# Graph attention layer on eight cores: the sources' layer norm folded into weights, an exponential's scale and a 64-row product; projections on row halves; adjacency turned to bytes on ScalarE

## The chip, the cores and the metric

The kernel runs on the 8 cores of one Trainium2 chip. Each core computes 512 of the 4096 target rows and reads all 4096 source rows; there is no exchange between cores. The time is the device time of the slowest core in microseconds. In a core, TensorE (PE) multiplies, and its weight loads are shown apart (PEld); VectorE (DVE), ScalarE (ACT) and GpSimd (POOL) compute; SyncE (SP) issues every DMA of this kernel, in order.

## The reference

One layer of graph attention with a feed-forward part, in float32, with 4096 sources and targets, D = 512, 8 heads of 64:

```python
hs = layer_norm(x, ln1_scale, ln1_bias)            # sources
ht = layer_norm(h_target, ln1_scale, ln1_bias)     # targets
hs = where(smask, hs, 0.0); ht = where(tmask, ht, 0.0)
q = (ht @ Wq + bq).reshape(T, H, HD) / sqrt(HD)
k = (hs @ Wk + bk).reshape(S, H, HD)
v = (hs @ Wv + bv).reshape(S, H, HD)
logits = where(adj != 0, einsum('thd,shd->hts', q, k), -1e30)
ctx = einsum('hts,shd->thd', softmax(logits), v).reshape(T, D)
ht = layer_norm(ht + where(tmask, ctx @ Wo + bo, 0.0), ln2_scale, ln2_bias)
ht = where(tmask, ht, 0.0)
out = layernorm(x + ht + gelu(ht @ W1) @ W2)
```

## The kernel before

**Tiling.** The sources go through in 8 chunks of 512 (NC = 8), each of 4 tiles of 128 (QT = 4). Heads go in 4 pairs (PAIRS = 4). A unit u is one source tile against one head pair and all 512 targets: 16 units make a chunk, 128 units the attention. Products of projections and scores keep float32's accuracy from three products of hi and lo parts in fp32r (`x = hi + lo`), so each 128-deep step is three matmuls.

**A source tile's way.** SP loads the 128x512 tile into `z`. DVE takes its moments (L629, L634, L636), POOL its inverse deviation (L429), DVE two small factors (L646, L649), ACT normalises (L500), POOL multiplies by ln1_scale (L434), DVE adds ln1_bias (L657). PE transposes it through the identity (L966, four products, "T"), ACT copies the hi part out of PSUM (L510), DVE the lo part (L676). From the transposed chunk PE makes K for one head pair ("K", 12 products of all 128 rows) and V for one source tile ("V", 12 more), both at L986. ACT takes a finished K (L513, with its bias) or V (L518), DVE the lo part of K (L682).

**A unit.** PE makes the scores (L1001, `scores`): six matmuls of 64 rows, two at a time, one head in the lower and one in the upper 64 rows of the array, three such pairs. ACT takes the exponential of both heads at once (L573; L577 is one head alone), with a shift found once per head pair (`first_shift`, L692 to L696) and the scale 1/8. DVE multiplies by the adjacency as bytes (L703) and adds to the sums for the denominators (L720). PE multiplies with V (L1012, `products`): four float32 matmuls per unit pair and head, each of 64 columns and recorded as two, two at a time side by side in columns. The adjacency comes as int32, 2 tiles at a time, and DVE turns it into bytes (L686).

**The order around it.** PE's order is written out: for each even u, scores(u), the projection planned for units u and u+1 (12 products of all 128 rows), a T or another small task, scores(u+1), and then the products of the two units before. `plan` says which task stands where; a chunk's 16 units hold the 4 K and 4 V tasks and the 4 T tasks of chunks ahead. The score banks hold one unit, so scores(u+1) waits for the exponential of u. `prob` has four buffers, so the exponential of u waits for the products and the addition of u-4. ACT, DVE, POOL and SP each have their own list in the same order of u.

**The start and the end.** Ahead of unit 0, PE has the four T and four V tasks of chunk 0, the four transposes of the targets (TQ), Q for three head pairs and K for the first. After unit 127 come the output projection (L1053), the second norm, the feed-forward part (L1115 up, L1125 down) with weights split by ACT (L597) and POOL (L468), and the last norm. A second block holds the same work done carefully, and runs only where a guard finds numbers out of range; it is skipped here.

## Time and profile before

| | us |
|---|---|
| median of 3 runs | 645.12 (645.09 to 645.27) |
| the profiled execution | 645.63 |
| its span on the slowest core (core 3) | 643.8 |
| PE busy, of the span | 584.4 (91%) |
| DVE busy | 519.1 (81%) |
| ACT busy | 279.4 (43%) |
| POOL busy | 154.0 (24%) |
| DMA over the span | 32.79 MB read, 53 GB/s |

The spans of the eight cores lie between 640.4 and 643.8 us, with a mean granted clock of TensorE of 0.965 to 0.972. A busy PE is not PE at its peak: matmuls are pipelined and the records overlap, so the distance between two starts says more than the length of one. From PE's first scores of chunk 1 to those of chunk 6 the busy share is 100% or nearly, at the full clock; the rest is in the start, in chunk 0 and after chunk 6.

### The profile page before, as it was taken

The numbers are of one execution on the slowest core, as the hardware profiler recorded it, in microseconds if no ns is written. First come the engines' busy times: TensorE is split into PE (matmuls) and PEld (weight loads), VectorE is DVE, ScalarE is ACT, GpSimd is POOL, SyncE is SP. The second block draws the span as 40 slices with busy tenths as digits, with TensorE's granted clock in tenths as the row PEclk, the third lists the DMA queues.
The fourth block names the chain that finished last, engine by engine and source line by source line (L and its number), as shares of the span: only waits on it lengthen the run. The fifth ranks groups of instructions, "written<-read, shape, count | busy, mean of one in ns | idle before, by whom it ended". The sixth has DMA issues, their size and how long they took to land.

```text
span 643.8 us, 7923 instructions; the slowest of 8 cores (640.4 to 643.8 us)
## 1 busy us (share of the span) xinstructions
PE 584.4 (91%) x2829; PEld 360.3 (56%) x2829; DVE 519.1 (81%) x671; ACT 279.4 (43%) x357; POOL 154.0 (24%) x104
## 2 busy tenths in 40 slices
PE   1879698799899999999999999999999995999992
PEld 0657444455555655555655556555545454888872
DVE  4886978789999999999999999988897728334344
ACT  3533453354444454454454444544444431433320
POOL 1653301122123222232222232100000022544421
PEclk9869989999999999999999999999999897999997
DMA  7701212210110120020021001003004930000001
GB/s 196 263 1 33 65 34 60 71 34 17 53 47 17 27 82 23 17 82 17 18 66 50 18 17 65 1 2 98 1 1 144 332 112 1 2 0 1 1 0 70
DMA packets 15966, 34.42 MB, mean 53 GB/s; under 512 B 1456, under 2 KB 1456, under 8 KB 15920
## 3 DMA queue, kind: packets, MB, share of 16 engines
q1 hardware_dynamic: 15920, 33.85, 17.1%
q8 instruction: 24, 0.39, 0.3%
q14 instruction: 22, 0.18, 0.1%
HBM read 32.79 MB, written 1.05 MB: 53 GB/s over the span
## 4 chain that ended last, share of the span: by engine, by line
PE 75%; DVE 10%; issue 7%; ACT 3%; POOL 2%; DMA 1%; SPq 0%; POOLq 0%; DVEq 0%; ACTq 0%
PE w_ps L986 24%; PE acc_ps L1012 17%; PE s_ps L1001 16%; PE acc_ps L1115 6%; DVE prob L703 3%; PE s_ps L1125 2%; PE acc_ps L1125 2%; PE w_ps L966 2%; PE acc_ps L986 2%; DMA rows<-in_ln_bias 1%; PE w_ps L1026 1%; PE acc_ps L1053 1%; DVE stats L629 1%; ACT prob L573 1%; DVE ht L657 1%
## 5 line engine op out<-in xcount | busy, mean ns | idle before, releaser
L703 DVE TENSOR_TENSOR prob<-prob,edge 128x1024 f32<-128x1024 f32 x128 | 163.0, 1274 | 22.4 <-ACT prob L573 16.8
L573 ACT ACTIVATE prob<-s_ps,top 128x1024 f32<-128x1024 f32 x115 | 128.4, 1117 | 117.9 <-PE s_ps L1001 92.6
L720 DVE TENSOR_TENSOR sums<-sums,prob 128x1024 f32<-128x1024 f32 x120 | 148.9, 1241 | 4.2
L1001 PE MATMUL s_ps<-q,kst 64*128 64x512 f32 x768 | 124.9, 430 | 5.0 <-ACT prob L573 3.5
L1012 PE MATMUL acc_ps<-prob,v 128*64 128x512 f32 x512 | 126.8, 617 | 0.0
L429 POOL TENSOR_TENSOR rstd<-var_e,minus_half 128x1 f32<-128x1 f32 x44 | 46.5, 1058 | 297.6 <-DVE var_e L636 297.6
L1001 PEld LDWEIGHTS s_ps<-q,kst 64*128 64x128 f32 x768 | 62.9, 186 | 78.9 <-issue 41.5
L986 PE MATMUL w_ps<-zt,wkv 128*128 128x512 f32 x372 | 95.3, 404 | 0.7 <-DVE q L682 0.5
L986 PE MATMUL w_ps<-wkv,zt 128*128 128x512 f32 x336 | 84.7, 401 | 0.0
L986 PEld LDWEIGHTS w_ps<-zt,wkv 128*128 128x128 f32 x372 | 68.1, 190 | 25.0 <-issue 9.2
L468 POOL TENSOR_TENSOR w<-w_raw,w 128x1024 fp32r<-128x1024 f32 x16 | 38.2, 2393 | 155.6 <-ACT w L597 155.6
L986 PEld LDWEIGHTS w_ps<-wkv,zt 128*128 128x128 f32 x336 | 60.9, 188 | 22.0 <-issue 10.2
L1012 PEld LDWEIGHTS acc_ps<-prob,v 128*64 128x64 f32 x512 | 31.7, 139 | 61.9 <-issue 55.1
L914 DVE TENSOR_TENSOR q<-prob,q 128x512 fp32r<-128x512 f32 x16 | 28.1, 1759 | 47.3 <-ACT q L617 47.3
L434 POOL TENSOR_TENSOR z<-z,rows 128x512 f32<-128x512 f32 x30 | 56.2, 1877 | 11.4 <-ACT z L500 11.4
L1115 PE MATMUL acc_ps<-q,w 128*128 128x512 f32 (+1 forms) x216 | 48.1, 377 | 3.4 <-DVE q L676 3.4
L1115 PEld LDWEIGHTS acc_ps<-q,w 128*128 128x128 f32 x216 | 38.9, 199 | 10.6 <-DVE q L676 4.1
L513 ACT ACTIVATE kst<-w_ps,cols 128x512 fp32r<-128x512 f32 x31 | 21.4, 689 | 48.9 <-PE w_ps L986 48.9
L518 ACT COPY v<-w_ps 128x512 f32<-128x512 f32 x28 | 16.4, 587 | 47.9 <-PE w_ps L986 47.9
L597 ACT CAST w<-w_raw 128x1024 fp32r<-128x1024 f32 x16 | 16.7, 1048 | 42.8 <-PE s_ps L1125 41.6
L966 PE MATMUL w_ps<-ident,z 128*128 128x128 f32 x112 | 17.8, 283 | 16.7 <-DVE z L657 12.6
L500 ACT ACTIVATE z<-z,shift_m,rstd_m 128x512 f32<-128x512 f32 x32 | 25.8, 819 | 10.4 <-DVE shift_m L649 10.3
(111 smaller groups left out, 518.8 us busy)
## 6 DMA issues: line engine op xcount, KB each, us to landing
z<-in_x SPq DMA_DIRECT2D x32, 256.0 KB, 2.7
...
ht<-in_h_target SPq DMA_DIRECT2D x4, 256.0 KB, 9.0
...
```

Source lines behind the costliest of these rows:

```text
L429: pool.tensor_tensor(rstd[:, n % 2, tile], var_e[:, n % 2, tile], mem["minus_half"][:, tile], ALU.pow).then_inc(rstd_ok, 1)
L434: pool.tensor_tensor(rows[:, q], rows[:, q], scale1, ALU.mult).then_inc(z_scaled, 1)
L468: pool.tensor_tensor(w12[:, f % WR, 1], raw(f), w12[:, f % WR, 0].bitcast(F32), ALU.subtract).then_inc(f_lo_ok, 1)
L573: act.activation(prob[:, u % PR], s_ps[:], ACT.Exp, bias=top[:, 2, m:m + 1], scale=QSCALE).then_inc(exp_ok, 2)
L703: dve.tensor_tensor(prob[:, u % PR], prob[:, u % PR], edge[:, p % 2, j].unsqueeze(1).broadcast_to([P, 2, T]), ALU.mult).then_inc(prob_ok, 1)
L720: dve.tensor_tensor(sums[:, m], first, prob[:, u % PR], ALU.add).then_inc(added, 1)
L914: dve.tensor_tensor(g_lo[:, f % GR], g32[:, f % 2], g_hi[:, f % GR].bitcast(F32), ALU.subtract).then_inc(g_lo_ok, 1)
L966: last = pe.transpose(result[:, k * P:(k + 1) * P], rows[:, q, k * P:(k + 1) * P], ident[:])
L986: last = pe.matmul(result, x, y, start=(k == 0 and i == 0), stop=(k == KT - 1 and i == 2))
L1001: last = pe.matmul(s_ps[:, h], kst[rows, m, b, j * P:(j + 1) * P], q[rows, m], start=(i == 0), stop=(i == 2))
L1012: last = pe.matmul(acc_ps[rows, m], v_sb[:, p % 2, j, m * P + h * HD:m * P + (h + 1) * HD], prob[:, u % PR, h], start=((p, j) == (FIRST, 0 ...
L1115: last = pe.matmul(up_bank(f)[:, targets], w12[:, f % WR, b, cols], h2t[a][:, k, targets], start=(k == 0 and i == 0), stop=(k == KT - 1 an ...
```

## The change

The main block is written anew (`fast`, with its own plan and memory); the careful block stays and is now used as well where a node's mask is not one.

**Sources.** The host also gives x transposed (`xt`), which SP loads as 4x128 columns per tile in place of PE's transposing, and each tile of x is still loaded into `z` (two buffers) for its moments. The norm is not applied to the rows: K and V are made from the raw x, with ln1_scale folded into Wk and Wv when these are split, and 1/deviation of a source goes into the exponential's scale (for K) and into ACT's copy of V. What is left of the norm, the mean, the deviation, ln1_bias and K's bias, is a product of 64 rows per K or V task (`rank_product`): sums over the weights' rows (`rank_sums`, once) against rows of -mean and deviation. The rows come from columns of statistics: SP writes these to DRAM (`cols_out`), reads them back turned into rows (`rows_in`, elements of 4 bytes) and copies them to three more places (`rows_again`).

**Projections.** From unit 0 on, K and V tasks go in twos (`project_both`): each 128-row step is cut in two halves of 64 rows, and while one task uses the upper rows the other uses the lower. A part is 24 matmuls of 64 rows; part 0 stands between scores(u) and scores(u+1), part 1 at the next even unit. No V task stands ahead of unit 0 any more, chunk 0 has 14 tasks in place of 9 and chunk 7 one in place of three.

**Adjacency.** ACT turns it into bytes in two passes (absolute value, sign) after the exponentials of units 9 and 13 of a chunk. POOL has one power of 128x4 per chunk in place of four small ones and four multiplications.

In the file the old block stays as it is for the careful run, so that the diff adds lines and takes hardly any away:

```diff
+        def edges(c, i):
+
+            sizes = adj[:].bitcast(F32)
+            act.wait_ge(adj_in, 16 * (2 * c + i + 1))
+            act.activation(sizes, adj[:], ACT.Abs).then_inc(sizes_ok, 1)
...
+            act.activation(edge[:, c % 2, 2 * i:2 * i + 2], sizes, ACT.Sign).then_inc(edge_ok, 1)
...
+            scale = x_scale[:, p % 3, j:j + 1]
...
+                act.activation(prob[:, u % PR], s_ps[:], ACT.Exp, bias=top[:, 3, m:m + 1], scale=scale).then_inc(exp_ok, 2)
...
+                act.activation(v_sb[:, c % 2, q], result, ACT.Copy, scale=x_rstd[:, c % 3, q:q + 1]).then_inc(act_took, 1)
...
+            act.copy(zt[c % 2][0][:, :, cols], xt[:, :, cols]).then_inc(x_hi_ok, 1)
...
+            dve.tensor_tensor(lo[:, :, cols], xt[:, :, cols], hi[:, :, cols].bitcast(F32), ALU.subtract).then_inc(x_lo_ok, 1)
...
+        def project_both(both, part):
...
+            for k in range(KT):
+                for i, (a, b) in enumerate(((0, 0), (1, 0), (0, 1))):
+                    for n, task in enumerate(both):
+                        x, y = product(task, (UPPER, LOWER)[(n + part) % 2], k, a, b)
+                        last = pe.matmul(task_bank(task), x, y, start=((part, k, i) == (0, 0, 0)), stop=False)
...
+            if part == 1:
+                for task in reversed(both):
...
+                    rank_product(task)
...
+        def rank_sums(i):
...
+            for k in range(KT):
+                last = pe.matmul(rank_ps[i], rank_cols[:, k], w_raw[:, k], start=(k == 0), stop=(k == KT - 1 and i == 1))
...
+        def rows_in(c):
...
+            sp.wait_ge(rank_dma, 80 * c + 16)
+            with nc.allow_non_contiguous_dma(reason="columns of statistics become rows"):
+                sp.dma_start(rank_raw[0:4].rearrange("r (q p) -> r q p", q=QT),
+                             scr_cols[c % 2].rearrange("p (r q) -> r q p", r=4)).then_inc(rank_dma, 16)
...
+        def rows_again(c):
+            sp.wait_ge(rank_dma, 80 * c + 32)
+            for at in (32, 64, 96):
+                sp.dma_start(rank_raw[at:at + 4], rank_raw[0:4]).then_inc(rank_dma, 16)
...
+        load_x(0, 0)
+        load_x(0, 1)
+        sp.wait_ge(ident_ok, 6)
+        sp.dma_start(bk_row, io["bk_row"]).then_inc(cols_in, 16)
+        load_x(0, 2)
+        load_x(0, 3)
+        for q in range(QT):
+            load_xt(0, q)
+        load_w(1)
...
+        rank_rows(0)
+        take(("K", 0, 0))
+        weights_hi("V", 0)
+        weights_hi("V", 1)
+        rank_hi_rows(1)
...
+        weights_lo(dve, "V", 1)
+        take(("K", 0, 0))
+        rank_lo_rows(1)
```

`load_x(0, 2)` waits until DVE has the moments of x's first tile, which stand in DVE's list behind the norm, the weights' split and the lo parts of the targets. The last two pieces are the ends of ACT's and of DVE's list for the start: DVE's lo part of the first K stands behind its half of Wv's split, and this behind ACT's copies of Wv.

PE in a steady chunk, before. The names are the products' outputs and operands: `s_ps` scores, `acc_ps<-prob,v` the products, `w_ps<-wkv,zt` or `zt,wkv` a V or K task, `w_ps<-ident,z` a source tile's transposing.

```order
153 L1001 MATMUL s_ps<-q,kst 128x512 x6
154 L1012 MATMUL acc_ps<-prob,v 64x512 x4
155 L1001 MATMUL s_ps<-q,kst 128x512 x6
156 L986 MATMUL w_ps<-zt,wkv 128x512 x12
157 L1001 MATMUL s_ps<-q,kst 128x512 x6
158 L1012 MATMUL acc_ps<-prob,v 64x512 x4
159 L1001 MATMUL s_ps<-q,kst 128x512 x6
160 L986 MATMUL w_ps<-wkv,zt 128x512 x12
161 L966 MATMUL w_ps<-ident,z 128x128 x4
162 L1001 MATMUL s_ps<-q,kst 128x512 x6
```

PE in a steady chunk, now: the end of a part 1 with its two 64-row products, and the start of the next part 0 (24 rows of L2158 stand in each part, the two tasks in turn).

```order
723 L2158 MATMUL f_w_ps<-f_zt,f_wkv 128x512
724 L2158 MATMUL f_w_ps<-f_wkv,f_zt 128x512
725 L2131 MATMUL f_w_ps<-f_rank_w,f_rank_x 128x512
726 L2131 MATMUL f_w_ps<-f_rank_x,f_rank_w 128x512
727 L2191 MATMUL f_s_ps<-f_q,f_kst 128x512 x6
728 L2202 MATMUL f_acc_ps<-f_prob,f_v 64x512 x4
729 L2191 MATMUL f_s_ps<-f_q,f_kst 128x512 x6
730 L2158 MATMUL f_w_ps<-f_zt,f_wkv 128x512
```

The transposes are gone from the row, a projection between two scores is now in matmuls of 64 rows as the scores are, and every second one ends in two rows of L2131.

ACT in a steady chunk, before: takes of K or V, the hi part of a transposed tile, the normalising, the exponentials.

```order
99 L513 ACTIVATE kst<-w_ps,cols 128x512
100 L573 ACTIVATE prob<-s_ps,top 128x1024 x2
101 L518 COPY v<-w_ps 128x512
102 L510 CAST zt<-w_ps 128x4x128
103 L500 ACTIVATE z<-z,shift_m,rstd_m 128x512
104 L573 ACTIVATE prob<-s_ps,top 128x1024 x2
```

ACT in a steady chunk, now: K and V together, the hi part from `xt`, the columns of statistics, and the two passes over the adjacency.

```order
106 L1685 CAST f_kst<-f_w_ps 128x512
107 L1691 ACTIVATE f_v<-f_w_ps,f_x_rstd 128x512
108 L1647 CAST f_zt<-f_xt 128x4x128
109 L1659 ACTIVATE f_x_cols<-f_x_mv 128x4
110 L1660 CAST f_x_cols<-f_x_std 128x4
111 L1745 ACTIVATE f_prob<-f_s_ps,f_top,f_x_scale 128x1024 x2
112 L1647 CAST f_zt<-f_xt 128x4x128
113 L1745 ACTIVATE f_prob<-f_s_ps,f_top,f_x_scale 128x1024
114 L1707 ACTIVATE f_adj<-f_adj 128x1024
115 L1711 ACTIVATE f_edge<-f_adj 128x1024
116 L1745 ACTIVATE f_prob<-f_s_ps,f_top,f_x_scale 128x1024
```

K and V now fall due at one moment ahead of one exponential, and two whole passes stand between the exponentials of units 9 and 10; no load of a table stands between them.

PE at the start, before (from the first instruction; `ht` are targets) and now.

```order
1 L966 MATMUL w_ps<-ident,z 128x128 x8
2 L986 MATMUL acc_ps<-wkv,zt 128x512 x12
3 L966 MATMUL acc_ps<-ident,z 128x128 x4
4 L986 MATMUL acc_ps<-wkv,zt 128x512 x12
5 L966 MATMUL acc_ps<-ident,z 128x128 x4
6 L986 MATMUL s_ps<-wkv,zt 128x512 x24
7 L966 MATMUL w_ps<-ident,ht 128x128 x8
8 L966 MATMUL acc_ps<-ident,ht 128x128 x8
```

```order
1 L2097 MATMUL f_acc_ps<-f_ident,f_ht 128x128 x16
2 L2140 MATMUL f_w_ps<-f_tq,f_wq 128x512 x36
3 L2175 MATMUL f_acc_ps<-f_sums,f_rows 128x512 x4
4 L2177 MATMUL f_acc_ps<-f_rows,f_edge 128x512
5 L2140 MATMUL f_w_ps<-f_tq,f_wq 128x512 x12
6 L2140 MATMUL f_w_ps<-f_zt,f_wkv 128x512 x12
7 L2131 MATMUL f_w_ps<-f_rank_x,f_rank_w 128x512
8 L2191 MATMUL f_s_ps<-f_q,f_kst 128x512 x6
9 L2175 MATMUL f_acc_ps<-f_v,f_rows 128x512 x4
10 L2158 MATMUL f_w_ps<-f_wkv,f_zt 128x512 x24
```

The targets come first, the V tasks stand behind the first scores, and the sums over the weights' rows (L2175, float32) stand once ahead of the last Q and once behind the first scores.

## Rows read from the trace of the kernel before

**Rows 1.** Stretches: start:end, length, busy PE, PEld, DVE, ACT, POOL, PEclk, DMA share, GB/s.

```profile
0.00:56.41 56.41, 34.81 (x129) 27.09 (x129) 40.21 (x78) 23.05 (x32) 25.57 (x28) 0.88 0.48 140
56.41:131.10 74.69, 61.12 (x291) 35.19 (x290) 60.11 (x89) 31.58 (x41) 14.01 (x11) 0.95 0.19 53
...
296.90:351.40 54.50, 54.50 (x274) 31.04 (x272) 53.26 (x66) 27.35 (x32) 13.00 (x8) 1.00 0.14 39
...
459.65:508.28 48.63, 45.82 (x266) 25.07 (x264) 40.28 (x39) 22.29 (x32) 0.00 (x0) 0.96 0.34 108
```

**Rows 2.** Timeline of PE in a steady chunk: start, length, instructions.

```profile
303.50 0.96 PE L1001 MATMUL s_ps<-q,kst 64*128 64x512 f32 x6
...
307.26 0.60 PE L966 MATMUL w_ps<-ident,z 128*128 128x128 f32 x4
307.78 0.96 PE L1001 MATMUL s_ps<-q,kst 64*128 64x512 f32 x6
308.68 1.94 PE L1012 MATMUL acc_ps<-prob,v 128*64 128x512 f32 x8
310.54 0.96 PE L1001 MATMUL s_ps<-q,kst 64*128 64x512 f32 x6
...
314.37 0.97 PE L1001 MATMUL s_ps<-q,kst 64*128 64x512 f32 x6
```

**Rows 3.** The same within one unit's scores: the matmuls running at three moments.

```profile
300.74 0.74 PE L1001 MATMUL s_ps<-q,kst 64*128 64x512 f32 x4
...
301.07 0.63 PE L1001 MATMUL s_ps<-q,kst 64*128 64x512 f32 x4
...
301.31 0.40 PE L1001 MATMUL s_ps<-q,kst 64*128 64x512 f32 x2
```

**Rows 4.** Timeline of PE's weight loads in the feed-forward part, of 128 rows.

```profile
609.07 2.68 PEld L1115 LDWEIGHTS acc_ps<-q,w 128*128 128x128 f32 x12
611.79 0.19 PEld L1125 LDWEIGHTS acc_ps<-w,q 128*128 128x128 f32 x1
```

**Rows 5.** Timeline of ACT in a steady chunk, from a finished V task.

```profile
307.45 0.59 ACT L518 COPY v<-w_ps 128x512 f32<-128x512 f32 x1 [1.72 <-PE w_ps L986]
307.94 0.59 ACT L510 CAST zt<-w_ps 128x512 fp32r<-128x512 f32 x1
...
309.13 1.11 ACT L573 ACTIVATE prob<-s_ps,top 128x1024 f32<-128x1024 f32 x1
```

**Rows 6.** ACT's groups by line and form at the start: busy us, mean ns | idle before.

```profile
L494 ACT CAST wq<-sums 128x1024 fp32r<-128x1024 f32 x2 | 2.1, 1056 | 0.0
```

**Rows 7.** DVE's groups by line and form in the steady chunk of rows 1.

```profile
L657 DVE SCALAR_TENSOR_TENSOR z<-rows,nm,z 128x512 f32<-128x512 f32 x4 | 3.0, 745 | 0.0
...
L676 DVE TENSOR_TENSOR zt<-w_ps,zt 128x512 fp32r<-128x512 f32 x4 | 2.7, 684 | 0.0
L686 DVE TENSOR_SCALAR edge<-adj 128x1024 uint8<-128x1024 int32 x2 | 1.8, 900 | 0.0
```

**Rows 8.** Timeline of POOL at the start.

```profile
31.09 2.56 POOL L481 TENSOR_TENSOR wq<-sums,wq 128x1024 fp32r<-128x1024 f32 x1 [1.27 <-ACT wq L494]
```

**Rows 9.** Timeline of DVE at the start.

```profile
10.76 0.69 DVE L665 TENSOR_TENSOR z<-z,rows 128x512 f32<-128x512 f32 x1 [3.19 <-DMA rows<-in_ln_bias]
...
31.42 2.78 DVE L657 SCALAR_TENSOR_TENSOR ht<-rows,nm,ht 128x512 f32<-128x512 f32 x1
```

**Rows 10.** Timeline of PE from the start into chunk 0.

```profile
42.96 5.26 PE L986 MATMUL acc_ps<-zt,wq 128*128 128x512 f32 x12 [1.45 <-ACT zt L510]
...
65.13 0.99 PE L1001 MATMUL s_ps<-q,kst 64*128 64x512 f32 x6
```

**Rows 11.** The page's DMA issues: KB each, us from issue to landing.

```profile
z<-in_x SPq DMA_DIRECT2D x32, 256.0 KB, 2.7
...
nm_i<-in_nodemask SPq DMA_DIRECT2D x1, 18.0 KB, 3.9
```

**Rows 12.** Timeline of PE in the last chunk.

```profile
468.65 0.97 PE L1001 MATMUL s_ps<-q,kst 64*128 64x512 f32 x6 [1.43 <-ACT prob L577]
```

More of the change, by code:

```diff
@@ L314, in source @@
         if n in (1, PERIODS + 1, PERIODS + 2):
-            ready = {1: [(s, 16) for s in ht_in]}.get(n, [(y_ok if n > PERIODS + 1 else h1_ok, q + 1) for q in range(QT)])
+            ready = {1: [(ht_in, 16 * QT)] * QT}.get(n, [(y_ok if n > PERIODS + 1 else h1_ok, q + 1) for q in range(QT)])
             return ht, ST, ready
@@ L347, in load_w @@
                 rows = io["W" + WEIGHTS[i].lower()].rearrange("(k p) n -> p k n", p=P)
-                sp.dma_start(split_w[i][1][:, parts].bitcast(F32), rows[:, parts]).then_inc(w_in[i][half], 16)
+                sp.dma_start(split_w[i][1][:, parts].bitcast(F32), rows[:, parts]).then_inc(w_in[i], 16)
         ht_rows = io["h_target"].rearrange("(q p) d -> q p d", p=P)
@@ L492, in weights_hi @@
             parts = W_HALF[half]
[L493 removed]
+            act.wait_ge(w_in[i], 16 * 2)
             act.copy(hi[:, parts], w_raw[:, parts].bitcast(F32)).then_inc(w_hi_ok, 1)
@@ L1147, in attempt, with fast_plan, put @@
     return {"sync": sync, "gpsimd": gpsimd, "scalar": scalar, "vector": vector, "tensor": tensor}
+HEAD_X = 2
+def fast_plan():
+    tasks, bank, fill, after = [], {}, {}, {}
+    def put(task, b):
+        tasks.append(task)
+        bank[task] = b
+    for q in range(QT):
+        put(("TQ", q), 2 + q)
+    for m in range(PAIRS - 1):
+        put(("Q", m), m % 2)
+    put(("Q", PAIRS - 1), 1)
+    put(("K", 0, 0), 0)
+    first = ((("V", 0, 0), ("V", 0, 1)), (("K", 0, 1), ("V", 0, 2)), (("K", 0, 2), ("V", 0, 3)), (),
+             (("K", 0, 3), ("V", 1, 0)), (("K", 1, 0), ("V", 1, 1)), (("K", 1, 1), ("V", 1, 2)), (("K", 1, 2), ("V", 1, 3)))
+    for pair, both in enumerate(first):
+        if both:
+            fill[2 * pair] = (both, (0, 1))
+    for p in range(1, NC - 1):
+        for m in range(PAIRS):
+            both = (("K", p, PAIRS - 1) if m == 0 else ("K", p + 1, m - 1), ("V", p + 1, m))
+            u = UNITS * p + QT * m
+            fill[u], fill[u + 2] = (both, (0,)), (both, (1,))
+    fill[UNITS * (NC - 1)] = ((("K", NC - 1, PAIRS - 1),), (0, 1))
+    for u in sorted(fill):
+        both, parts = fill[u]
+        if 1 in parts:
+            for i, task in enumerate(both):
+                put(task, i)
+    for at in (6, 8, 10, 12, 14):
+        u = UNITS * (NC - 1) + at
+        after[u] = ("D", (at - 6) // 4) if at % 4 == 2 else ("B", (at - 8) // 4)
+        put(after[u], 1)
+    for task in (("B", PAIRS - 2), ("D", PAIRS - 1), ("B", PAIRS - 1)):
+        put(task, 1)
+    for q in range(QT):
+        put(("H", q), q % 2)
+    return tasks, bank, fill, after
@@ L1176, in _ @@
                 engines["tensor"](pe)
-        with nc.Block() as block:
-            again = attempt(nc, io, scr, mem, careful=True)
+        with ExitStack() as second, nc.Block() as block:
+            again = attempt(nc, io, scr, regions(second, nc), careful=True)
             def if_out_of_range(eng, work):
```

969 lines of the change are left out of this document (956 added, 13 removed).

## Prediction

> **What bounds the kernel now.** The table of stretches comes first [rows 1]. In a steady chunk PE is busy 54.50 of 54.50 us at the full clock, with DVE right behind (53.26) and ACT at half (27.35): every row that PE loses there is time gained, up to DVE's pace. It is otherwise in three places: the start (56.41 us, PE 34.81), chunk 0 (74.69, PE 61.12) and chunk 7 (48.63, PE 45.82). There waits set the time. Then the timeline of PE in the steady chunk, of which the reader takes only the starts [rows 2]: scores to scores through a projection is 3.83 us (310.54 to 314.37), with a transposed tile 4.28 (303.50 to 307.78), and scores to scores through the products is 2.76 (307.78 to 310.54), of which the scores are 0.90 and the products 1.86. A chunk is four of each kind: 8 x 2.76 + 4 x 3.83 + 4 x 4.28 = 54.5.
>
> **Part 1, the transposes go.** Four tiles a chunk at 4.28 - 3.83 = 0.45: 1.8 us a chunk, all of it on the bound. What ACT and DVE did for them stays, from `xt` in place of PSUM.
>
> **Part 2, fewer changes of the array's form.** One unit's scores are three pairs of 64-row matmuls, starting at 300.74, 301.07 and 301.31 [rows 3], and the next form's matmul starts 0.90 behind the first: 0.33, 0.24, 0.33. Twelve products of 128 rows among their like take 2.72 us, 0.227 each [rows 4]; between scores they take 3.83 - 0.90 = 2.93. So a stay in one form costs some 0.2 us more than its matmuls, whatever its length. After the change scores, part and scores are one stay of 3 + 12 + 3 = 18 pairs in place of three stays. What a pair costs inside a long series of 64-row pairs no row shows. The nearest are 0.24 (the middle of three) and 0.227 (128 rows); above, the first pair's 0.33 bounds it, below, 0.227. I take 0.233, since the middle pair is of the same kind and its printed time is rounded to 0.01. Then 0.33 + 16 x 0.233 + 0.33 = 4.39 against 0.90 + 2.93 + 0.90 = 4.73: 0.34 less, 8 times a chunk, 2.7 us.
> The Trainium skill has the rule behind this (TensorEngine Tiling (Array Packing), Key Properties): a change of the tiling mode drains TensorE, a change of tile does not, and tiles work independently. The rows agree as to the stays; whether the second half of the rule holds for 24 matmuls in a row no run shows yet. By the rule the pairs would cost no more than 0.227, and the chunk 0.9 us less than by the row.
>
> **Part 3, the 64-row products.** A K and a V of one part 1 use different halves: one pair, 0.233, 4 times a chunk: 0.9 us more.
>
> **Part 4, ACT's order.** From a finished V task at 307.45 ACT is at its next copy 0.49 later [rows 5], and a 512-wide one from memory is half of 1056 ns [rows 6]. Now K (0.59), V (up to 0.1 more, as it takes a scale) and at units 6 and 10 a tile's hi part stand together: with 0.1 of overlap each, 0.49 + 0.58 + 0.46 = 1.53 behind the part's end, which lies 0.2 behind the start of scores(u+1). The exponential starts 1.73 behind these scores, ends at 2.85, and PE wants to go on at 2.76: 0.15 late, and 0.45 where the columns of statistics come too. Without the hi part it is hidden. 0.6 us a chunk. The two passes over the adjacency, 2.1 us by rows 6, stand behind the exponentials of units 9 and 13. Unit 10's then starts 0.4 late and has 2 us before PE needs it: nothing, with a part's 2.8 us as the cover; in chunk 7, where there is none, there is no adjacency left to turn.
>
> **Part 5, DVE and POOL.** DVE loses the bias (3.0), the adjacency (1.8) and some small factors (1 by estimate), and swaps 2.7 for 2.7 [rows 7]. POOL's multiplications go, and these held it up: a DVE operation of 0.75 took 2.78 while POOL's 2.56 ran [rows 8, 9]. I make it 47.5 us of 51.4, so that DVE stays the second. ACT comes to 29.5.
>
> **A steady chunk** is 54.5 - 1.8 - 2.7 + 0.9 + 0.6 = 51.5. Chunks 1 to 6 last 328.55 now (131.10 to 459.65), six times 54.5 and 1.6 more; six times 51.5 is 309.0: **-19.5**.
>
> **Chunk 7** has one K in place of three. Where no task stands between scores, PE waits 1.43 for the exponential, 0.96 + 1.43 = 2.39 [rows 12], so that a task taken away saves 3.83 - 2.39 = 1.44; at the second some 1 us more since another small task fills that wait: **-3.7**. The feed-forward part is unchanged; the second norm loses two small operations: -0.3.
>
> **The start and chunk 0.** Its end is at 131.10 now. I follow the new lists with the durations above. ln1_bias is waited for until 10.76 [rows 9]; now four target tiles are ahead of it, two x tiles less: 12. Eight row operations of 0.7, three moments (1.1 each by estimate, one row operation and two small ones), a split (1.2, with up to 2.6 of POOL's beside it) and four lo parts of 0.68: Q starts at 27, 16 earlier than 42.96 [rows 10]. This lead is lost again. The loads of x(0, 2), `xt` and Wk are issued only when DVE has its first moments of x behind all this, at 27 to 28. At 2.7 us a tile [rows 11] the last hi part is at 35, the columns at 36, their way through DRAM is 3 + 3 us and `rows_in` between them. It moves 2048 elements of 4 bytes. The nearest row is 128 pieces of 144 bytes in 3.9 us [rows 11]; if it were by the piece it would be some 16 times the part above the 2.7 of a load, 20 us, and if by the latency 3. I take 7, since pieces of one queue follow closely: K's first product ends at 51.
> The Trainium skill (DMA: Bandwidth & Descriptors, Rules for kernel authors) warns of just this access, strided in its last dimension: one descriptor per element. No run shows it yet; in the sum it is the 7.
> Behind it ACT splits Wv, DVE its lo part and only then K's: the first scores at 57 (56.41 now). Then the sums over Wv's rows, four float32 products of two records each at 1.86/4 = 0.46 [rows 2], 3.7 us or twice that at the low clock (a Q of 12 products took 5.26 there, not 2.72), whose rows and a DVE part stand ahead of the first maximum; the part 0, and so the second scores at 70 in place of 65.13 [rows 10]. From there to chunk 1: four parts more than now (some 5 tasks x 2.8 = 14) but the maximum of heads 2 to 4 is hidden under two parts, and less stalls: 66.5 against 65.97. Chunk 0 ends at 136.5: **+5.4**, from -3 (rows early, full clock) to +14.
>
> **Sum.** -19.5 - 3.7 - 0.3 + 5.4 = -18.1. The profiled execution has a span of 643.8 and took 645.63, 0.5 above the median; against the median of 645.12 the forecast is **627.0 us**, 2.8% less.
>
> **Rivals.** (a) *The pairs don't run at full pace in a long series.* 24 matmuls and 24 weight loads in 2.8 us are 58 ns an instruction; in the scores only the first 12 follow so. At 0.33 a pair, six chunks of 148 pairs and chunk 0's 175 are 0.10 x 1063 = 103 us more: 730. It decides from 18.1/1063 = 0.017, that is a pair of 0.250. For it: nothing in the rows but the first pair. Against it: the middle one. This is the case that ends slower. (b) *The statistics' rows come late.* In a steady chunk the columns are ready at unit 6 and ACT copies the rows after unit 13's exponential, 7 x 3.2 = 22 us later, 15 of them for `rows_in`. Should it take 20 with other loads ahead of it, ACT stands 5 us, of which PE feels some 3, in each of 7 chunks: 648, slower from 2.6 a chunk. For it: the small pieces and that SP issues all in order, with waits in between. Against it: 7 us as estimated. (c) *DVE takes over.* If its idle stretches between the later exponentials add 2 to 3 us to 47.5 plus overlaps, a chunk is 53: 636. For it: 53.26 of 54.50 busy now. Against: 4 us less work. (d) *The start costs nothing and a pair 0.227*: -5.4 and -5.3 beside the forecast, 616.
>
> **How the numbers follow.** Forecast 0.66, its own range 615 to 637, from 0.227 to 0.24 a pair (6 down, 7 up) and the start's ends; (d) is its lower end. (a) 0.10, (b) 0.08, (c) 0.12, and 0.04 for a start so long that the gain goes. The range is 612 to 642: it takes in (c) and leaves (a) and (b) out. Within 0.2%, about what a measurement of this kernel can tell from no change, lie the bounds of (b) and (c): 0.03. Faster 0.85, slower 0.12.
>
> **What would show it.** Scores to scores through a part: 3.5 us, and 3.7 with the 64-row products, in place of 3.83 and 4.28; a steady chunk of 51.5; a distance of 0.233 between pairs. The chain still on PE, with short waits for ACT's exponential only at units 7 and 11. First scores near 57, second near 70, chunk 1 from 136. It is wrong if PE's rows show gaps inside a part (a), if ACT waits long ahead of the copy of the rows (b), or if DVE is busy all through a chunk (c).

## The result and the profile after

| | before | after |
|---|---|---|
| median of 8 runs, us | 645.40 | 667.58 (665.67 to 669.02) |
| profiled execution / its span | 645.63 / 643.8 | 664.71 / 660.4 (core 7) |
| PE busy | 584.4 | 573.6 |
| DVE busy | 519.1 | 461.9 |
| ACT busy | 279.4 | 305.0 |

The changed kernel takes 1.0339 times as long, with a 95% interval of 1.0322 to 1.0356. The forecast of 627.0 us had the sign wrong. In some executions one die of the chip was disturbed (one of the eight of before here, at 688.3 us); the medians and ratios of the experiments are taken over the others.

The table of stretches of the kernel after answers to [rows 1]. The bounds are the first scores of each chunk; the columns are start and end, length, busy time (instructions) of each engine, granted clock, DMA share and GB/s:

```profile
0.00:63.86 63.86, 29.14 (x87) 19.96 (x88) 32.95 (x60) 20.18 (x32) 20.54 (x31) 0.90 0.64 161
63.86:149.90 86.04, 77.82 (x514) 49.96 (x514) 53.77 (x75) 39.44 (x53) 2.02 (x2) 0.93 0.28 57
149.90:214.30 64.40, 53.83 (x363) 32.41 (x361) 47.95 (x56) 30.94 (x37) 1.01 (x1) 0.93 0.31 67
214.30:270.30 56.00, 52.99 (x362) 32.61 (x360) 47.22 (x54) 30.37 (x36) 1.91 (x1) 0.96 0.25 58
270.30:324.30 54.00, 50.92 (x363) 32.03 (x362) 45.20 (x51) 30.38 (x36) 1.91 (x1) 1.00 0.26 60
324.30:376.80 52.50, 50.93 (x364) 32.16 (x362) 46.60 (x53) 30.38 (x36) 1.91 (x1) 1.00 0.26 61
376.80:428.70 51.90, 50.80 (x364) 31.89 (x362) 46.57 (x53) 30.39 (x36) 1.91 (x1) 1.00 0.15 33
428.70:479.20 50.50, 50.50 (x364) 32.15 (x362) 41.76 (x38) 27.37 (x28) 0.00 (x0) 1.00 0.09 32
479.20:524.90 45.70, 40.31 (x245) 20.84 (x243) 38.83 (x36) 23.82 (x34) 0.00 (x0) 0.96 0.55 184
```

The reader sees a staircase. Chunk 6 is one block of PE at 50.50 us, four less than before and one less than forecast. Chunk 1 takes 64.4, chunk 2 56.0, and the excess fades to nothing at chunk 6, the first in which no statistics have to come. The ledger against the kernel before, in us of the span:

| stretch | before | after | difference | forecast |
|---|---|---|---|---|
| to the first scores | 56.41 | 63.86 | +7.5 | +0.6 |
| chunk 0 | 74.69 | 86.04 | +11.4 | +4.8 |
| chunks 1 to 6 | 328.55 | 329.3 | +0.8 | -19.5 |
| chunk 7 and the tail | 184.1 | 181.2 | -3.0 | -4.0 |

Together +16.6, the difference of the spans. Another 2.5 us lie outside the span: 664.71 - 660.4 = 4.3 after, 1.8 before.

PE's timeline in chunk 6, which answers to [rows 2] and [rows 3] (start, length, engine, line, operation, tiles, shape, count), shows that the cheap part is as forecast:

```profile
428.68 0.96 PE L2191 MATMUL f_s_ps<-f_q,f_kst 64*128 64x512 f32 x6
429.48 0.39 PE L2158 MATMUL f_w_ps<-f_wkv,f_zt 64*128 64x512 f32 x1
...
431.98 0.39 PE L2158 MATMUL f_w_ps<-f_wkv,f_zt 64*128 64x512 f32 x1
...
432.21 0.84 PE L2191 MATMUL f_s_ps<-f_q,f_kst 64*128 64x512 f32 x6
432.98 1.94 PE L2202 MATMUL f_acc_ps<-f_prob,f_v 128*64 128x512 f32 x8
434.85 0.98 PE L2191 MATMUL f_s_ps<-f_q,f_kst 64*128 64x512 f32 x6
...
438.43 0.39 PE L2131 MATMUL f_w_ps<-f_rank_w,f_rank_x 64*128 64x512 f32 x1
438.65 0.84 PE L2191 MATMUL f_s_ps<-f_q,f_kst 64*128 64x512 f32 x6
```

Eleven pair distances from 429.48 to 431.98 make 2.50: 0.227 each, for a pair as for one 128-row product [rows 4]. Scores to scores through a part is 3.53 (forecast 3.5), with the 64-row products 438.65 - 434.85 = 3.80 (3.7), through the products of the units 2.64.

Within chunks 1 to 6 the statistics' way takes most of it back. ACT's timeline at the start of chunk 1:

```profile
148.67 0.69 ACT L1691 ACTIVATE f_v<-f_w_ps,f_x_rstd 128x512 f32<-128x512 f32 x1
159.15 0.62 ACT L1667 CAST f_rank_x<-f_rows 128x512 fp32r<-128x512 f32 x1 [9.79 <-DMA f_rows<-f_rows]
159.68 1.20 ACT L1745 ACTIVATE f_prob<-f_s_ps,f_top,f_x_scale 128x1024 f32<-128x1024 f32 x1
```

and SP's queue beside it (start and length of an issue):

```profile
143.85 0.34 SPq L1444 DMA_DIRECT2D scr_cols<-f_x_cols  x1
146.95 0.64 SPq L1453 DMA_DIRECT2D f_rows<-scr_cols  x1
155.98 1.85 SPq L1459 DMA_DIRECT2D f_rows<-f_rows  x3
```

The columns leave at 143.85, and the rows are whole at 159.1. Nine of these 15.3 us are `rows_in`, the 2048 elements of 4 bytes, from 146.95 until the copies may go at 155.98 (9.0 to 9.8 us in all eight chunks). ACT stands for it ahead of an exponential, and PE with it:

```profile
160.93 1.65 PE L2191 MATMUL f_s_ps<-f_q,f_kst 64*128 64x512 f32 x6 [7.28 <-ACT f_prob L1745]
162.50 2.76 PE L2202 MATMUL f_acc_ps<-f_prob,f_v 128*64 128x512 f32 x8
```

Its first scores-to-scores distance in chunk 1 is 11.01, not 3.53. Behind the wait the granted clock is at its lower level, 0.50 from 157.4 to 164.2, so that the products take 2.76 in place of 1.94 and the second distance is 4.27 in place of 2.65.

In chunks 1 to 5 the same transfer hurts in a second place, near unit 13. SP's queue and ACT in chunk 2:

```profile
246.44 0.64 SPq L1453 DMA_DIRECT2D f_rows<-scr_cols  x1
247.13 4.86 SPq L1427 DMA_DIRECT2D f_xt<-in_xt  x1
255.75 1.87 SPq L1459 DMA_DIRECT2D f_rows<-f_rows  x3
257.66 0.46 SPq L1432 DMA_DIRECT2D f_adj<-in_adj_t  x1
```

```profile
262.11 1.06 ACT L1707 ACTIVATE f_adj<-f_adj 128x1024 f32<-128x1024 int32 x1 [2.51 <-DMA f_adj<-in_adj_t]
263.21 1.06 ACT L1711 ACTIVATE f_edge<-f_adj 128x1024 uint8<-128x1024 f32 x1
264.17 0.60 ACT L1667 CAST f_rank_x<-f_rows 128x512 fp32r<-128x512 f32 x1
```

Here the rows are in time, but the adjacency's load stands behind their copies on SP's queue, and ACT waits 2.51 for it, ahead of an exponential. PE's scores 14 to 15 take 6.15, 5.87, 5.94, 4.43 and 3.92 in chunks 1 to 5, where chunk 6 has 3.80. The lower clock follows here too (0.50 from 212.0 to 215.4 and from 266.6 to 270.0): the distance behind them is 3.89 and 4.40 in chunks 1 and 2, in place of 2.65.

### The profile page after: what moved, and what is told of

The parts are those of the page before. It is cut to its first block, busy times and chain, and to the rows that moved or that the text cites. A ratio compares the mean times of both kernels' runs of the same rounds, so it can differ in the third digit from the quotient of the medians.

```text
span 660.4 us, 9291 instructions; the slowest of 8 cores (651.7 to 660.4 us)
## 1 busy us (share of the span) xinstructions
PE 573.6 (87%) x3527; PEld 371.9 (56%) x3527; DVE 461.9 (70%) x554; ACT 305.0 (46%) x394; POOL 75.4 (11%) x62
## 4 chain that ended last, share of the span: by engine, by line
PE 57%; DMA 12%; DVE 7%; ACT 6%; issue 4%; SPq 1%; ACTq 0%; POOLq 0%; POOL 0%; DVEq 0%
PE f_w_ps L2158 17%; PE f_acc_ps L2202 12%; PE f_s_ps L2191 11%; PE f_acc_ps L2305 7%; DMA f_rows<-scr_cols 7%; PE f_acc_ps L2315 3%; PE f_s_ps L2315 3%; ACT f_prob L1745 3%; DMA f_adj<-in_adj_t 2%; DVE f_prob L1900 2%; DMA scr_cols<-f_x_cols 2%; DVE f_sums L1921 2%; SPq L1459 1%; PE f_w_ps L2216 1%; PE f_acc_ps L2243 1%
## 5 line engine op out<-in xcount | busy, mean ns | idle before, releaser
L1900 DVE TENSOR_TENSOR f_prob<-f_prob,f_edge 128x1024 f32<-128x1024 f32 x128 | 156.3, 1221 | 74.3 <-ACT f_prob L1745 66.5
L1745 ACT ACTIVATE f_prob<-f_s_ps,f_top,f_x_scale 128x1024 f32<-128x1024 f32 x114 | 137.5, 1206 | 120.7 <-PE f_s_ps L2191 104.4
L2158 PE MATMUL f_w_ps<-f_wkv,f_zt 64*128 64x512 f32 x768 | 183.0, 392 | 0.0
L2158 PE MATMUL f_w_ps<-f_zt,f_wkv 64*128 64x512 f32 x720 | 176.9, 392 | 0.0
L2191 PE MATMUL f_s_ps<-f_q,f_kst 64*128 64x512 f32 x768 | 121.5, 419 | 37.6 <-ACT f_prob L1745 25.6
L1921 DVE TENSOR_TENSOR f_sums<-f_sums,f_prob 128x1024 f32<-128x1024 f32 x120 | 147.0, 1225 | 4.1
L2158 PEld LDWEIGHTS f_w_ps<-f_wkv,f_zt 64*128 64x128 f32 x768 | 138.7, 186 | 11.3 <-issue 0.8
L2158 PEld LDWEIGHTS f_w_ps<-f_zt,f_wkv 64*128 64x128 f32 x720 | 134.1, 187 | 16.7
L2202 PE MATMUL f_acc_ps<-f_prob,f_v 128*64 128x512 f32 x512 | 130.6, 633 | 0.0
L2191 PEld LDWEIGHTS f_s_ps<-f_q,f_kst 64*128 64x128 f32 x768 | 69.3, 188 | 104.1 <-ACT f_prob L1745 45.8
L2202 PEld LDWEIGHTS f_acc_ps<-f_prob,f_v 128*64 128x64 f32 x512 | 32.1, 140 | 62.1 <-issue 50.8
L1749 ACT ACTIVATE f_prob<-f_s_ps,f_top,f_x_scale 128x512 f32<-128x512 f32 x28 | 20.3, 774 | 16.6 <-PE f_s_ps L2191 16.6
```

What stands on the lines that cost most here:

```text
L1745: act.activation(prob[:, u % PR], s_ps[:], ACT.Exp, bias=top[:, 3, m:m + 1], scale=scale).then_inc(exp_ok, 2)
L1749: act.activation(prob[:, u % PR, h], s_ps[:, h], ACT.Exp, bias=top[:, 3, m:m + 1], scale=scale).then_inc(exp_ok, 1)
L1900: dve.tensor_tensor(prob[:, u % PR], prob[:, u % PR], edge[:, p % 2, j].unsqueeze(1).broadcast_to([P, 2, T]), ALU.mult).then_inc(prob_ok, 1)
L1921: dve.tensor_tensor(sums[:, m], first, prob[:, u % PR], ALU.add).then_inc(added, 1)
L2158: last = pe.matmul(task_bank(task), x, y, start=((part, k, i) == (0, 0, 0)), stop=False)
L2191: last = pe.matmul(s_ps[:, h], kst[rows, m, b, j * P:(j + 1) * P], q[rows, m], start=(i == 0), stop=(i == 2))
```

## Experiments

Each is an edit of the changed kernel or of the run named. Times are medians; the chunks' lengths and the distances were read from the starts of PE's scores. The edits are excerpts, cut at `...`. The kernel before, run beside each group of experiments, took 646.4 us (runs 1 to 4), 646.1 (5 to 8), 646.8 (9 and 10) and 646.6 (11 and 12), so that differences between the groups are good to about 1 us.

**1. The rows' way without 4-byte pieces.** DVE turns the 16 columns (padded to 32) in blocks of 32 x 32; the rest goes in larger pieces and straight to all four places.

```
+            for b in range(4):
+                sp.dma_start(scr_cols[c % 2][:, b], x_turn[32 * b:32 * b + 16]).then_inc(rank_dma, 16)
...
+            for at in (0, 32, 64, 96):
+                sp.dma_start(rank_raw[at:at + 4], scr_cols[c % 2].rearrange("(r q) b p -> r (q b p)", r=4)).then_inc(rank_dma, 16)
...
+            dve.transpose(x_turn[:], mem["x_cols"][:].rearrange("p i r q -> p (i r q)").bitcast(F32)).then_inc(x_cols_ok, 1)
```

> Changed kernel, but the columns of statistics are turned by DVE in blocks of 32 x 32, go out in pieces of 128 bytes and come back in pieces of 2 KB, straight to the four places. Theory A (the way of these rows through DRAM, some 16 us, sets the excess): chunk 1's first stall (PE 11.0 us from scores to scores) falls by about 9, and the stalls of 2.5 us around units 13 to 15 of chunks 1 to 5, which come from SP standing in front of the adjacency's load, go: 22 us less than the changed kernel's 667.6, about 646. Theory B (ACT simply has too much to do, the adjacency's two passes above all): only chunk 1's 9 us go, 658. Theory C (the excess sits in the start's order and the low clock there): within 3 us of 667.6.

Measured 646.8 us: 21 less, as theory A has it. Chunks 1 to 6 take 52.0, 51.7, 51.7, 51.7, 51.7 and 50.5. Its SP and ACT at the same place:

```profile
143.21 1.71 SPq L1447 DMA_DIRECT2D scr_cols<-f_x_turn  x4
147.65 1.65 SPq L1456 DMA_DIRECT2D f_rows<-scr_cols  x4
```

```profile
150.99 0.62 ACT L1668 CAST f_rank_x<-f_rows 128x512 fp32r<-128x512 f32 x1 [2.52 <-DMA f_rows<-scr_cols]
```

From 15.3 us the way has come to 7.8, and of ACT's wait of 2.52 hardly anything reaches PE: chunk 1's first distance is 3.75. The stalls at unit 14 are gone too, with ACT's work as it was, so B's share is small. The start is not touched (first scores at 63.76, 63.86 in the changed kernel), so part of the loss is C's, and the rows' way is not what sets the first scores.

**2. One load moved on SP's queue.** The pieces stay, only the order changes (in chunk 0 another half of the adjacency goes behind `rows_in`).

```
+            if p + 1 < NC:
+                load_adj(p + 1, 1)
             if p + 2 < NC:
                 rows_again(p + 2)
-            if p + 1 < NC:
-                load_adj(p + 1, 1)
```

> Changed kernel, with one load moved on SP's queue: the second half of the next adjacency tile goes ahead of the three copies of the rows (in chunk 0 the first half of the tile after it goes behind the statistics of chunk 2). Theory A, in the form that ACT's wait of up to 2.8 us for the adjacency is what its late issue costs: 2.4 us less in each of chunks 1 to 5 and 1 or 2 at chunk 1's start, about 654. Theory B (ACT's load): the passes still stand there, under 3 us less, 665. If the rows are late as well, the wait only moves from the adjacency to the rows after unit 13: 664.

Measured 656.4 us, in one run, which is theory A's 654 rather than the others' 664 and 665. Its chunks 2 to 5 take 51.8 each. ACT has the same passes in the same place, now without a wait:

```profile
252.63 1.21 ACT L1745 ACTIVATE f_prob<-f_s_ps,f_top,f_x_scale 128x1024 f32<-128x1024 f32 x1 [2.22 <-PE f_s_ps L2191]
253.74 1.05 ACT L1707 ACTIVATE f_adj<-f_adj 128x1024 f32<-128x1024 int32 x1
254.82 1.06 ACT L1711 ACTIVATE f_edge<-f_adj 128x1024 uint8<-128x1024 f32 x1
255.78 0.61 ACT L1667 CAST f_rank_x<-f_rows 128x512 fp32r<-128x512 f32 x1
```

Chunk 1 is still 60.1 long, with 9.90 at its head: that is the rows' own lateness.

**3. The adjacency on DVE in one pass.**

```
         def edges(c, i):
 
+            if c > 0:
+                return
...
+            if p < LAST and at in (9, 13):
+                i = (at - 9) // 4
+                dve.wait_ge(adj_in, 16 * (2 * (p + 1) + i + 1))
...
+                dve.tensor_scalar(edge[:, (p + 1) % 2, 2 * i:2 * i + 2], adj[:], 0, None, ALU.not_equal).then_inc(edge_ok, 1)
```

> Changed kernel, with the adjacency turned by DVE in one pass of 0.9 us from chunk 1 on, in place of two of 1.05 us by ACT (the same places, behind units 9 and 13). Theory A: the load is as late as before, and DVE stands for it instead of ACT, with the same products behind it: 663 to 668. Theory B (ACT's load): 2 x 2.1 us of ACT a chunk go, of which PE felt 2.5 us in five chunks: about 655.

Measured 658.1 us. By its number theory B is nearer, but the trace says otherwise: chunks 2 to 5 are 51.6 to 51.7, against 51.8 in run 2 where ACT keeps both passes. The passes' own time is worth some 0.1 us a chunk. DVE helps since it comes to the tile later than ACT would. ACT would ask for it right behind the exponential; DVE first has the mask that follows this exponential and an addition, comes 2.4 us after the start of the mask, and its row has no wait:

```profile
255.88 1.23 DVE L1900 TENSOR_TENSOR f_prob<-f_prob,f_edge 128x1024 f32<-128x1024 f32 x1 [0.38 <-ACT f_prob L1745]
...
258.29 0.69 DVE L1996 TENSOR_SCALAR f_edge<-f_adj 128x1024 uint8<-128x1024 int32 x1
```

My expectation under A, that DVE would stand in ACT's place, was wrong for that reason.

**4. The row halves undone.**

```
+            task = both[part]
             for k in range(KT):
                 for i, (a, b) in enumerate(((0, 0), (1, 0), (0, 1))):
-                    for n, task in enumerate(both):
-                        x, y = product(task, (UPPER, LOWER)[(n + part) % 2], k, a, b)
...
+                    x, y = product(task, slice(0, P), k, a, b)
```

> Changed kernel, with the projections' row halves undone: part 0 is one task in twelve products of 128 rows, part 1 the other, the two 64-row products as before. If the form's changes cost what the prediction took (0.34 us each of 8 parts a chunk), 2.7 us a chunk come back in chunk 6 (50.5 to 53.2) and less in those where stalls cover it: 8 to 16 us more than 667.6, about 680. If the halves are worth nothing in a full chunk: 667.

Measured 674.85 us, 7.3 more. Chunk 6, which has no stalls, goes from 50.50 to 53.81; its parts stand as before the change:

```profile
435.94 0.96 PE L2187 MATMUL f_s_ps<-f_q,f_kst 64*128 64x512 f32 x6
436.84 3.01 PE L2158 MATMUL f_w_ps<-f_zt,f_wkv 128*128 128x512 f32 x12
439.78 0.96 PE L2187 MATMUL f_s_ps<-f_q,f_kst 64*128 64x512 f32 x6
```

439.78 - 435.94 = 3.84 in place of 3.53. The halves are worth 3.3 us a chunk, more than the 2.7 forecast. In the changed kernel more than half of that is hidden behind the stalls: chunks 1 to 6 together are 8.9 us longer than without this edit, not 20. Another 2.3 us come back outside the span, where this kernel takes 2.0 us and the changed one 4.3.

**5. The start's loads in another order**, on run 1.

```
         load_x(0, 1)
+        for q in range(QT):
+            load_xt(0, q)
+        load_w(1)
         sp.wait_ge(ident_ok, 6)
```

ACT's and DVE's splits of these tiles move ahead of the later moments with them, and both engines take Q's first product ahead of the statistics.

> The kernel with the rows by blocks (646.8), with the start's loads in another order: the tiles of the transposed sources and Wk go ahead of the two source tiles that wait for DVE's first moments, and ACT and DVE split those tiles ahead of the later moments. Theory S1 (the start is late because SP stands 5 us and more for DVE's moments with these loads behind it): Q's third product 6 us earlier, K's first product near 46 in place of 51.7, but DVE's parts of Wv still stand ahead of K's lower part, so the first scores near 60 (63.8) and the whole 2 to 6 us less, 643. Theory S2 (the load of Wq and DVE's row operations set it): under 1 us.

Measured 637.6 us, 0.9859 (0.9836 to 0.9882) of the kernel before. First scores 56.7 in place of 63.8: S1, and stronger than expected (2 to 6 us, first scores near 60). What went is PE's wait ahead of Q's third product, 6.4 us in run 1: Q's 36 products now follow one another. The wait of 8.10 us ahead of the first scores stays. Of the 9.2 us the first scores show 7.1, and in the two profiled executions 1.1 more lie behind chunk 6; the remainder is within what separates groups of runs.

**6. K's lower part first**, on run 5: DVE takes it ahead of Wv's split and of three moments, and the sums over Wv's rows stand ahead of the first scores.

```
-        for q in range(QT):
+        moments_of_x(1, 0)
+        take(("K", 0, 0))
+        weights_lo(dve, "V", 1)
+        for q in range(1, QT):
             moments_of_x(1, q)
-        weights_lo(dve, "V", 1)
-        take(("K", 0, 0))
...
-            scores(u)
             if u == 0:
                 rank_sums(1)
+            scores(u)
```

> As the run before, and DVE takes the lower part of K's first product ahead of Wv's and of three moments, while the sums over Wv's rows go ahead of the first scores, where PE stood 8.1 us. Theory S1: first scores near 54, second near 66, some 10 us less than 646.8: 636 to 638. If DVE's split of Wv next to POOL's is what the first part waits for anyway: second scores near 72, 642.

Measured 634.6 us (0.9823, 0.9786 to 0.9860), the first scores at 50.2 and the second at 66.1: the wait of 8.10 us is gone. Of 6.5 us at the first scores 4.8 reach the second and about 3 the end.

**7. ACT's hi parts at odd units**, on run 1. The columns of statistics move too, from unit 6 to 7 on ACT and from 7 to 8 on DVE.

```
-        return [(p + 2, (at - 4) // 2)] if p + 2 < NC and 4 <= at < 12 and at % 2 == 0 else []
+        return [(p + 2, (3, 5, 7, 11).index(at))] if p + 2 < NC and at in (3, 5, 7, 11) else []
```

> The kernel with the rows by blocks, with ACT's hi parts of source tiles moved from units 4, 6, 8 and 10 to 3, 5, 7 and 11, and the columns from unit 6 to 7 (DVE's from 7 to 8). Theory (ACT's order behind a finished part sets the two small stalls, scores 7 to 8 at 3.35 and 11 to 12 at 3.17 against 2.65): both go, 1.2 us in each of chunks 1 to 5, a chunk of 50.5 in place of 51.7: 6 us less than 646.8, 641. If the adjacency's passes at units 9 and 13 are behind them: no change.

Measured 642.8 us (0.9944, 0.9922 to 0.9966). Chunks 2 to 5 come from 51.7 to 50.6, chunk 1 stays at 51.9, with distances of 4.40 at scores 6 to 7 and 4.20 at 12 to 13 in place of 4.11 and 3.49: 4.4 us in four chunks, where 6 in five were expected. The cause is shown, the size was too large.

**8. Runs 5, 6 and 7 together.**

> The three last edits together, on the rows by blocks. If they add: 10 + 6 us less than 646.8, 631, and 2.2% faster than the kernel before. If the start's gain only moves the wait to chunk 0's maxima: 636.

Measured 630.8 us, 0.9756 (0.9726 to 0.9786): they add, 16.0 us less than run 1 where the three by themselves make 16.2.

**9. Two moves in chunk 0**, on run 8: three moments behind the first unit, and the adjacency's passes behind the second exponential.

```
-            if u == 0:
+            if u == 1:
                 edges(0, 1)
...
-            for c, q in moment_tiles(u):
+            for c, q in moment_tiles(u) if u else [(1, 1), (1, 2), (1, 3)]:
                 moments_of_x(c, q)
```

> The three edits together (631.2), and two moves in chunk 0: DVE takes the last three moments of chunk 1 behind the first unit, not ahead of the first maximum, and ACT turns the second half of the first adjacency tile behind the second exponential, not ahead of it. Theory (these two stand on the path): first to second scores 11 us in place of 15.7, second to third 3.4 in place of 5.5, and with less of PE's low clock behind it some 7 us less, 624. If the low clock comes whatever the waits are: 628. If Wv's split by DVE (4.0 us beside POOL's) holds the first part anyway: 629.

Measured 634.0 us (0.9806, 0.9780 to 0.9832): 3 us slower than run 8 and 10 behind the 624 expected, a miss. On core 7 the second scores come 10.1 behind the first and the third 3.5 behind them, as expected, but the fourth 9.8 behind the third. SP's queue and ACT on the same core, 7:

```profile
46.75 16.50 SPq L1424 DMA_DIRECT2D f_z<-in_x  x2
...
64.31 0.50 SPq L1434 DMA_DIRECT2D f_adj<-in_adj_t  x1
```

```profile
71.46 1.06 ACT L1708 ACTIVATE f_adj<-f_adj 128x1024 f32<-128x1024 int32 x1 [5.92 <-DMA f_adj<-in_adj_t]
```

The loads of z wait until the moved moments have emptied their buffers, and the adjacency stands behind them: the same mistake as in the change.

**10. The same pieces, then copies.** As run 1, but back to one place and copied from there, to part the pieces from the number of steps.

```
+            sp.dma_start(rank_raw[0:4], scr_cols[c % 2].rearrange("(r q) b p -> r (q b p)", r=4)).then_inc(rank_dma, 16)
...
             for at in (32, 64, 96):
                 sp.dma_start(rank_raw[at:at + 4], rank_raw[0:4]).then_inc(rank_dma, 16)
```

> The changed kernel with the columns turned by DVE in blocks as in the first run, but come back to one place and copied from there to the other three, as the changed kernel does: the pieces of 4 bytes alone are gone, the third step of the way stays. Theory A1 (the 4-byte elements are what is slow, some 6 of the 9.5 us between the load of the rows and their copies): within 2 us of the first run, 648, with a first stall in chunk 1 of 5 to 6 us. Theory A2 (the number of steps counts as much, each 3 us with SP standing in between): half of the gain, 656.

Measured 650.4 us, 1.0062 (1.0039 to 1.0085) of the kernel before. The second step now takes 1.5 us (147.35 to 148.85 below) in place of 9.0, with 8 DMA packets in that time in place of 2052:

```profile
147.35 0.25 SPq L1455 DMA_DIRECT2D f_rows<-scr_cols  x1
148.85 2.29 SPq L1460 DMA_DIRECT2D f_rows<-f_rows  x3
```

So of run 1's 21 us some 17 belong to the 4-byte elements and 3.6 to the third step (chunk 1 is 55.8 long, its first distance 5.93): A1, with a remainder a little larger than expected. The step out to DRAM changed with the pieces, from one issue and 3.1 us (143.85 to 146.95) to four issues and 4.9 (142.45 to 147.35), so that the 17 us are what is left of the elements' price when this is paid.

**11. That load ahead of them**, on run 9.

```
+        load_adj(0, 1)
         load_x(1, 2)
         load_x(1, 3)
         load_xt(1, 2)
         load_xt(1, 3)
-        load_adj(0, 1)
```

> The run with the first units moved (634.0), and on SP's queue the second half of the first adjacency tile ahead of the two source tiles that wait for DVE's moments, which had put it 5.9 us late. Theory (the two moves were right, and the load behind the moved moments ate them): first to second scores stay near 10, the third distance falls from 9.8 to 11.2 to about 6, chunk 0 from 84 to 89 us down to 80: 626 to 628. If something else is late there, such as the tile's own transfer beside the others: 631, as all three edits without the moves.

Measured 627.9 us, 0.9711 (0.9691 to 0.9731) of the kernel before: the fastest version here. On its eight cores chunk 0 takes 79.0 to 82.0 us and chunk 1 51.9 to 52.7, where run 9 has 83.8 to 89.3 in chunk 0.

```profile
52.40:133.00 80.60, 70.61 (x509) 46.01 (x508) 60.30 (x85) 39.31 (x53) 5.86 (x4) 0.98 0.26 73
133.00:185.10 52.10, 50.95 (x362) 31.06 (x360) 46.76 (x56) 30.75 (x37) 1.91 (x1) 1.00 0.28 83
```

**12. The row halves undone there**, where nothing stalls, by the diff of run 4.

> The kernel of the run before with the projections' row halves undone, as in the fourth run. In the changed kernel undoing them cost 7.3 us of the 3.3 a chunk that the last full chunk showed, since stalls took the rest. Without stalls all of it should show: 3.3 in each of chunks 1 to 6 and some 2 in chunk 0, 20 to 22 us more than that kernel, about 648. If the halves were worth only what the fourth run said: 634.

Measured 643.7 us, 15.8 more where 20 to 22 were expected, and 0.9954 (0.9942 to 0.9967) of the kernel before. Chunks 2 to 6 are 53.8 each against 50.4 to 50.6, so that in a chunk the mechanism shows at nearly its full size, 3.2 us, once the stalls are gone. By its span the kernel is 18.2 us longer (641.9 against 623.7); 2.4 come back outside the span, which the expectation had left out.

## Why the prediction was wrong

Against the forecast's own terms the profiled execution lost 20.3 us in chunks 1 to 6, 6.9 ahead of the first scores, 6.6 in chunk 0, 1.0 behind chunk 6 and 2.5 outside the span. It was also 2.9 us faster than the median, which makes up most of the remaining distance to 40.6.

**Part 1 and part 2, transposes and changes of form: right, the second too small.** A full chunk is 50.5 us; the forecast without ACT's 0.6 was 50.9. Undoing the halves (run 4) costs 3.3 us a chunk, where the prediction had 2.7. The prediction took 0.233 for a pair; the trace has 0.227, the lower bound. The prediction had this figure from the Trainium skill's rule that a change of mode drains TensorE and a change of tile does not (TensorEngine Tiling (Array Packing), Key Properties), and the trace agrees with it over 24 matmuls in a row. Rival (a), a pair that slows in a long series, is out.

**Part 3, the 64-row products: right,** 4 x (3.80 - 3.53) = 1.1 a chunk, forecast 0.9.

**Part 4, ACT's order: the place right, the size half.** The stalls are at scores 7 to 8 (3.35) and 11 to 12 (3.17) against 2.65: 1.2 us a chunk, forecast 0.6. Run 7 shows their cause. That the two passes over the adjacency cost nothing failed: their own time is nearly nothing (run 3 against run 2), but a pass waits for a load, and the prediction never asked when SP would issue that load.

**Part 5: right.** DVE has 45.2 to 47.2 us in chunks 2 to 5 (forecast 47.5), ACT 30.4 (29.5). Rival (c) is out.

**The steady chunk: the step that failed.** The sum took 51.5 us six times. There are 26.3 us of stalls above 6 x 50.5: 9.1 at the head of chunk 1, where the rows come late; 11.1 in the two distances at unit 14 of chunks 1 to 5 and the first of chunk 2, where the adjacency does; 6.1 from part 4. Some 5 us of the first two are not the waits themselves but the lower clock behind them (the second distance of chunk 1, those behind unit 14 of chunks 1 and 2, the first of chunk 2): PE is busy 53.83 and 52.99 us in chunks 1 and 2, 50.8 to 50.9 in chunks 3 to 5. Rival (b) named the cause, at a chance of 0.08, but as a matter of `rows_in` against 15 us of lead in a steady chunk. There the rows are in time. They are late for chunk 2 alone, whose columns leave at 143.85 while ACT wants the rows at 149.4, behind chunk 0's last unit; run 1 takes this stall away. The prediction counted the lead in the middle of the loop and not at its edge. The rest of the price, the adjacency behind the copies, was in no rival; run 2 takes this one away.

**The way of the rows: put in the wrong place.** The 7 us for `rows_in`, with 3 to 20 as bounds, were in the sum at the start alone. The step took 9.0 to 9.8 and the whole way 15.3; at the start it cost at most 0.6, and between the chunks, where the sum had nothing for it, it cost the stalls above. The Trainium skill's warning (DMA: Bandwidth & Descriptors, Rules for kernel authors) of one descriptor per element was quoted there. The trace agrees: while `rows_in` of chunk 2 ran, from 146.9 to 156.0, the DMA engines moved 2052 packets for its 2048 elements. Runs 1 and 10 show these elements to be the larger part of the loss: some 17 of 21 us.

**The start: 6.9 us short at the first scores, by another path than the forecast's.** Q started at 25.2 (27). The forecast had K's first product *end* at 51, held up by the rows. It started at 51.8 and ended at 54.7, and it was not the rows that held it, so that the nearness of the two numbers is luck:

```profile
38.61 5.49 PE L2140 MATMUL f_w_ps<-f_tq,f_wq 128*128 128x512 f32 x12 [4.97 <-DVE f_q L1880]
55.26 0.50 PE L2131 MATMUL f_w_ps<-f_rank_x,f_rank_w 64*128 64x512 f32 x1 [0.61 <-ACT f_rank_x L1667]
63.86 1.65 PE L2191 MATMUL f_s_ps<-f_q,f_kst 64*128 64x512 f32 x6 [8.10 <-DVE f_kst L1877]
```

PE stood 4.97 us ahead of Q's third product. DVE took its share of the first Q only behind the moments and the lo parts of `xt`, whose loads SP issued at 25.73. The sums over Wk's rows, for which the forecast had no term, took PE 5 us more ahead of the last Q. The rank product, which needs the rows, waited 0.61 us. With the short way of run 1 the first scores stay where they are, and with the loads moved (run 5) they come 7.1 us earlier.

The second wait, 8.10 us, comes from DVE's list, where K's lower part stands behind four moments of chunk 1 and Wv's split:

```profile
59.06 0.69 DVE L1830 BATCH_NORM_STATS2 f_x_stats<-f_z 128x6 f32<-128x512 f32 x1 [3.99 <-DMA f_z<-in_x]
61.10 2.11 DVE L1623 SCALAR_TENSOR_TENSOR f_wkv<-f_v,f_cols,f_wkv 128x512 fp32r<-128x512 f32 x2
63.13 0.68 DVE L1877 TENSOR_TENSOR f_kst<-f_w_ps,f_kst 128x512 fp32r<-128x512 f32 x1
```

DVE waits 3.99 us here for x(1, 2). Its load is not late because of the rows' copies: `z` has two buffers, and the load goes out at 54.07, when DVE is done with the moments of x(1, 0) at 54.04. In run 1, where the copies are out of the way, it goes out at 53.97:

```profile
53.97 1.15 SPq L1424 DMA_DIRECT2D f_z<-in_x  x2
```

The forecast had 6 us from the end of K's product to the first scores; it took 9.2. Run 6, with K's lower part ahead of all but one of these, brings the first scores 6.5 us forward. Runs 5 and 6 together are worth 13.6 us there.

**Chunk 0: 5.9 us short behind the second scores** (72.4 in place of 66.5). At 78.06 ACT took two V and at 79.22 turned adjacency ahead of an exponential, for which PE waited:

```profile
83.03 1.65 PE L2191 MATMUL f_s_ps<-f_q,f_kst 64*128 64x512 f32 x6 [4.29 <-ACT f_prob L1745]
```

Behind that wait the granted clock was at its lower level, 0.50 from 82.3 to 89.1, with pairs of 0.43 us in place of 0.23. With the adjacency behind the next exponential and its load in time (run 11), the second to the fourth scores take 8.2 us on the slowest core in place of 11.9 (8.0 to 8.6 over the cores, in place of 10.6 to 11.9), and the stretch behind the second scores falls from 72.4 to 69.1. What the other 2.6 us above the 66.5 are stays open.

**Chunk 7 and the tail:** chunk 7 saved 2.9 us (forecast 3.7) and what follows it nothing (0.3). The granted clock in chunk 7 was 0.96 in both kernels, so it does not explain the difference, which stays open.

**Outside the span** the prediction carried over the 1.8 us of before; it was 4.3, for a reason that stays open.

Run 11 ends at 627.9, close to the 627.0 of the forecast, and this makes the forecast no better: it priced an order that the changed kernel doesn't have.
